# Two gated residual layers on one core: gate weights and first inputs in halves at the heads of both queues, another step order on all five engines

## The chip, the cores and the metric

The kernel runs on one core of a Trainium2 chip. TensorE (PE) multiplies, VectorE (DVE) and ScalarE (ACT) work on what it leaves in PSUM, GpSimd (POOL) works from SBUF to SBUF, and SyncE (SP) and ScalarE issue the transfers. The metric is the device time of one execution in microseconds (us).

## The reference, cut to what matters

```python
def layer0(v, q):                       # v: 32 x 32 x 256, q: 32 x 128
    q_emb = relu(q @ W3 + b3)           # the gate, 32 x 256
    x = (n * v + sum(v, axis=1)) * q_emb[:, None, :]
    return relu(x @ W2 + b2)

def layer1(v, q):
    qe = relu(q @ W3 + b3)
    pairs = (v[:, :, None, :] + v[:, None, :, :]) * qe[:, None, None, :]
    h = relu(einsum('nijd,de->nije', pairs, W1) + b1)
    x = sum(h, axis=2)
    return relu(x @ W2 + b2)

x = x + layer0(x, cond_1024)
x = x + layer1(x, cond_1024)
```

There are 32 batches of 32 rows, with 256 features. `layer1` sums, for each row, the relu of 32 pair sums; as the pair sum is symmetric, the kernel needs half of the pairs, and treats a row with itself apart.

## The kernel before, in words

The 32 batches are four groups of eight; a group is 256 rows, stored with features on the partitions (two halves of 128 features, k = 0 and 1). No loop is left on the device: each engine has one stream of steps, written out by hand, and semaphores join the streams. An engine runs its steps strictly in the written order, so a step that waits holds all that stand behind it.

**Head.** SP and ACT issue the loads. `q_pack` holds the condition, the bias columns and the two gate weights; `q_sb[:, 0:Q0]` (the condition, the columns and layer 0's gate weights) is the first transfer of SP (L222), group 0 of x the first of ACT (L298). PE runs dummy products (`warm`, L617) on a bfloat16 tile that POOL has filled with ones (L276), then `gates(0)`, two products of 128 columns (L621), then dummies, `gates(1)`, a dummy, and `lin0_first` (L645), the linear map of layer 0 for group 0, in two parts. In between ACT turns the gate products into `qe` (L303), DVE sums x over a batch's rows (`summed`, L399), mixes (`first_mixed`, `mixed`) and gates (`first_gated`) the input, and POOL makes x times gate (`gated`, L241). `layer0` (L441) is the residual step on DVE, `shifted` (L314) its bias on ACT.

**Middle.** Group 0 (`OWN`) goes through layer 1 on POOL and DVE: `own1_half` on PE and `own_rows` on ACT give `aT`, POOL builds 16 tiles of pairs (`pair`, L266, in order with `low_part` and one `gated1`), DVE adds them up (`add_up`, L468). Groups 1 to 3 go through PE: `lin1_half` (L661), `rows` on DVE (its output a2), `high_part` on ACT and `low_part` on POOL split it in two parts; then for each of 12 chunks k `pair_sums(k)` makes four strips of pair sums with a selection matrix (L698 for the high, L702 for the low part; L695 for chunk 0), `cut(k, s)` takes the relu of strip s on DVE or ACT (the table `ON_VECTOR`, L41, says which strips are DVE's), and `sum_pairs(k)` (L717) gathers them. `pair_sums(k)` writes the same four banks that the cuts of chunk k-1 read, and waits strip by strip. After four chunks a group is turned (`turns`, L726) and goes through `lin2_half` (L738).

**End.** `lin2_own`, `turns_end` and `lin2_end` (L766) are PE's last steps; `layer1_end(t)` (L523) waits until both feature halves of `lin2_end(t)` are done and then makes two pieces of y; SP stores each piece pair.

Of the kernel before, what the change touches and what calls it, by code (L numbers as in the profile page):

```python
# [875 lines left out]
```

## Time and profile before

| | |
|---|---|
| median of 3 runs | 60.63 us (60.34 to 60.8) |
| the profiled execution, own time | 60.83 us |
| its span in the trace | 59.0 us |
| instructions | 993 |

The profiled execution's own time is 1.8 us more than its span: what lies ahead of the first and behind the last traced instruction. Times in rows are counted from the start of the span. In the page, part 2 cuts the span in 40 slices of 1.475 us; a digit is the busy share of a slice in tenths. The chain of waits lists in order of time what the end of the kernel depended on, step by step.

### The profile page before, as it was taken

How to read it: one execution, taken by the hardware profiler on the slowest of the kernel's cores; microseconds unless marked ns; L12 is line 12 of the kernel's file. 1: busy time of each engine (PE TensorE's matmuls, PEld its weight loads, DVE VectorE, ACT ScalarE, POOL GpSimd, SP SyncE). 2: the span in 40 equal slices, each digit the busy share in tenths (PEclk: the TensorE clock that was granted, in tenths of full speed). 3: DMA queues.
4: the chain of work that ended last, by engine and by line, in shares of the span. 5: the costliest groups of instructions: out<-in, count | busy, mean ns of one | idle time of the engine just before them, and what ended most of it. 6: DMA issues, size and time to landing. Idle time of an engine off the chain costs nothing.

```text
span 59.0 us, 993 instructions
## 1 busy us (share of the span) xinstructions
PE 53.7 (91%) x331; PEld 29.7 (50%) x331; DVE 46.5 (79%) x80; ACT 32.5 (55%) x68; POOL 39.8 (67%) x30
## 2 busy tenths in 40 slices
PE   1995999998999999999999999999999999999800
PEld 0232787884883866242373333527163255289700
DVE  0000869899989949989997999999899998998630
ACT  0081169323822875569994498978769758104000
POOL 4000077900999999999599999999999999300000
PEclk9999999999999999999999999999999999999996
DMA  0589999300000000000000000000004000000572
GB/s 0 88 195 352 335 364 350 108 0 0 0 0 0 0 0 0 17 0 0 0 0 0 0 6 0 0 0 11 0 0 178 0 0 0 0 0 0 214 243 77
DMA packets 3236, 3.74 MB, mean 63 GB/s; under 512 B 288, under 2 KB 2208, under 8 KB 3232
## 3 DMA queue, kind: packets, MB, share of 16 engines
q1 hardware_dynamic: 2512, 2.51, 12.9%
q10 hardware_dynamic: 720, 1.18, 6.7%
q8 instruction: 2, 0.03, 0.2%
q14 instruction: 2, 0.02, 0.1%
HBM read 2.64 MB, written 1.05 MB: 63 GB/s over the span
## 4 chain that ended last, share of the span: by engine, by line
PE 83%; DMA 9%; DVE 2%; issue 1%; DVEq 1%
PE sum_ps L717 20%; PE z_ps L632 10%; PE z_ps L698 10%; PE turn_ps L632 9%; DMA q_sb<-q_pack_in 9%; PE lin_ps L632 7%; PE end_ps L671 7%; PE z_ps L702 4%; PE lin_ps L671 4%; PE lin_ps L619 2%; PE end_ps L626 2%; PE turn_ps L723 2%; PE z_ps L695 2%; PE end_ps L632 1%; PE turn_ps L626 1%
## 5 line engine op out<-in xcount | busy, mean ns | idle before, releaser
L271 POOL TENSOR_TENSOR pairs<-aT 128x1024 f32<-128x1024 f32 x16 | 30.1, 1916 | 2.9 <-ACT aT L327 2.9
L340 ACT ACTIVATE h<-z_ps 128x512 f32<-128x512 f32 x36 | 19.0, 598 | 7.9 <-PE z_ps L702 6.5
L470 DVE TENSOR_REDUCE pair_sum<-pairs 128x32 f32<-128x1024 f32 x16 | 18.8, 1208 | 0.0
L717 PE MATMUL sum_ps<-h,gather_sb 128*32 128x512 f32 x96 | 12.6, 604 | 0.0
L500 DVE TENSOR_SCALAR h<-z_ps 128x512 f32<-128x512 f32 x12 | 8.0, 684 | 1.2 <-PE z_ps L702 1.2
L245 POOL TENSOR_TENSOR xq<-x_sb,qe 128x512 f32<-128x512 f32 (+1 forms) x4 | 3.7, 941 | 6.8 <-ACT qe L310 6.4
L619 PE MATMUL lin_ps<-warm_sb 128*128 128x512 bf16 (+1 forms) x15 | 6.0, 549 | 1.3 <-POOL warm_sb L276 1.3
L698 PE MATMUL z_ps<-high,pick_r 32*128 32x512 f32 x44 | 6.5, 496 | 0.0
L698 PEld LDWEIGHTS z_ps<-high,pick_r 32*128 32x128 f32 x44 | 2.7, 181 | 6.4 <-ACT h L340 4.2
L702 PE MATMUL z_ps<-low,pick_r 32*128 32x512 f32 x44 | 5.2, 398 | 0.0
L534 DVE TENSOR_SCALAR neg_b<-q_sb 128x4 f32<-128x4 f32 x1 | 0.2, 170 | 5.8 <-DMA q_sb<-q_pack_in 5.8
L322 ACT ACTIVATE x1b<-x,q_sb 128x256 f32<-128x256 f32 x8 | 4.0, 517 | 0.9 <-DVE x L445 0.9
L632 PE MATMUL z_ps<-zT,wl_sb 128*128 128x256 f32 x16 | 4.3, 430 | 0.0
L263 POOL TENSOR_TENSOR low<-a,high 128x512 fp32r<-128x512 f32 x3 | 3.8, 1282 | 0.6 <-ACT high L332 0.6
L717 PEld LDWEIGHTS sum_ps<-h,gather_sb 128*32 128x32 f32 x96 | 2.1, 108 | 4.2 <-issue 2.7
L671 PE MATMUL end_ps<-wl_sb,uT 128*128 128x256 f32 x16 | 4.0, 390 | 0.2 <-DVE uT L452 0.2
L632 PEld LDWEIGHTS z_ps<-zT,wl_sb 128*128 128x128 f32 x16 | 3.7, 230 | 0.7
L671 PEld LDWEIGHTS end_ps<-wl_sb,uT 128*128 128x128 f32 x16 | 2.9, 189 | 1.9 <-issue 1.5
L619 PEld LDWEIGHTS lin_ps<-warm_sb 128*128 128x128 bf16 x15 | 2.0, 140 | 3.6 <-issue 2.2
L632 PE MATMUL turn_ps<-zT,wl_sb 128*128 128x256 f32 x16 | 3.8, 379 | 0.0
L632 PE MATMUL lin_ps<-x2T,wl_sb 128*128 128x256 f32 x12 | 3.6, 405 | 0.0
L316 ACT ACTIVATE xb<-x_sb,q_sb 128x256 f32<-128x256 f32 x8 | 3.5, 502 | 0.0
(64 smaller groups left out, 67.0 us busy)
## 6 DMA issues: line engine op xcount, KB each, us to landing
x_sb<-xT_in ACTq DMA_DIRECT2D x4, 256.0 KB, 7.0
wl_sb<-w_lin_in SPq DMA_DIRECT2D x3, 256.0 KB, 7.3
outT<-y SPq DMA_DIRECT2D x3, 256.0 KB, 2.3
pick_sb<-pick_in SPq DMA_DIRECT2D x1, 256.0 KB, 8.4
outT<-y SPq DMA_DIRECT2D x2, 128.0 KB, 2.2
q_sb<-q_pack_in SPq DMA_DIRECT2D x1, 149.0 KB, 5.0
q_sb<-q_pack_in ACTq DMA_DIRECT2D x1, 128.0 KB, 4.9
b_sb<-b_in SPq DMA_DIRECT2D x1, 128.0 KB, 8.2
```

Source lines behind the costliest of these rows:

```text
L263: nc.gpsimd.tensor_tensor(low[:, g, :], a2[:, g, :], high[:, g, :], ALU.subtract).then_inc(s_low[g], 1)
L271: nc.gpsimd.tensor_tensor(pairs[:, n % SLOTS, :, :], rows.unsqueeze(2).to_broadcast([P, N, N]), rows.unsqueeze(1).to_broadcast([P, N, N]), ...
L322: nc.scalar.activation(half(x1b, g, k), half(x1, g, k), ACT.Identity, bias=q_sb[:, at:at + 1]).then_inc(s_x1b[g], 1)
L340: nc.scalar.activation(h[:, k % RING * STRIPS + s, :], z_ps[s][:, :], ACT.Relu).then_inc(s_h_act, 1)
L470: nc.vector.tensor_reduce(pair_sum[:, n * N:(n + 1) * N], pairs[:, n % SLOTS, :, :], mybir.AxisListType.X, ALU.add, apply_absolute_value=T ...
L500: nc.vector.tensor_scalar(h[:, k % RING * STRIPS + s, :], z_ps[s][:, :], 0.0, None, ALU.max).then_inc(s_h_dve, 1)
L619: nc.tensor.matmul(lin_ps[:, 0:width], warm_sb[:, 0:P], warm_sb[:, 0:width], start=True, stop=True)
L632: mm = nc.tensor.matmul(out, wl_sb[:, n, k, k_out * P:(k_out + 1) * P], rhs[:, k, :], start=(k == 0), stop=(k == KD - 1))
L671: mm = nc.tensor.matmul(lin1_ps(g)[:, t * D:(t + 1) * D], uT[:, g, (k * PER + t) * P:(k * PER + t + 1) * P], wl_sb[:, 1, k, :], start=(k = ...
L698: nc.tensor.matmul(z_ps[s][:, :], pick_r[at, c, :], high[at, g, :], start=True, stop=False)
L702: nc.tensor.matmul(z_ps[s][:, :], pick_r[at, c, :], low[at, g, :], start=False, stop=True).then_inc(s_z, 1)
L717: mm = nc.tensor.matmul(sum_ps[s * N:(s + 1) * N, :], gather_sb[:, c, :], h[:, k % RING * STRIPS + s, :], start=(c == 0), stop=(c == CHUNK ...
```

## The change

- q_pack's first part is cut in two: the condition, the columns and the gate weights of half k = 0 stay first on SP; the gate weights of k = 1 are first on ACT. Group 0 of x is cut in its two feature halves, second on either queue. Layer 1's weights move from SP to ACT, group 2 of x from ACT to SP. ACT issues six transfers instead of five.
- The dummy products read a constant that the program's preamble fills, so POOL's tile and PE's wait for it are gone. There are nine of 512 and six of 128 columns ahead of `gates(0)` (eight and three before), four of 128 and one of 512 behind it (two of 512), and none later (two more before).
- `gates(0)` waits for its halves one by one, and ACT makes each half of `qe` as it comes. `gates(1)` stands between the two parts of `lin0_first`.
- `lin2_end` signals each feature half, into banks of its own, and `layer1_end` waits for each.
- The order of steps changes on PE, DVE, ACT and POOL, and `ON_VECTOR` gives other strips to DVE (12 of 48, as before).

```diff
-ON_VECTOR = [(0,), (1,), (3,), (), (0, 1), (3,), (2,), (), (2, 3), (1,), (1,), (3,)]
+ON_VECTOR = [(3,), (1,), (1,), (), (0, 3), (1,), (2,), (1,), (2,), (3,), (0,), (3,)]
...
-        def gates_ps(layer):
-            return (end_ps, turn_ps)[layer]
+        def gates_ps(layer, k):
+            return ((end_ps, z_ps[2]), (turn_ps, turn_ps))[layer][k][:, k * P:(k + 1) * P]
...
-        lin_end = [z_ps[2], z_ps[3]]
+        lin_end = [(z_ps[2], z_ps[3]), (sum_ps, z_ps[0])]
...
-            sp.dma_start(q_sb[:, 0:Q0], q_pack[:, 0:Q0]).then_inc(s_q[0], 16)
+            sp.dma_start(q_sb[:, 0:Q_HALF], q_pack[:, 0:Q_HALF]).then_inc(s_q[0], 16)
+            sp.dma_start(x_sb[:, 0, 0:GR], xT[:, 0, 0:GR]).then_inc(s_x[0], 16)
             weight(0)
-            weight(1)
+            sp.dma_start(x_sb[:, 2, :], xT[:, 2, :]).then_inc(s_x[2], 16)
...
-            nc.gpsimd.memset(warm_sb[:, :], 1.0).then_inc(s_warm, 1)
             gated(0, 1)
             gated(1)
+            gated(3)
             gated(2)
-            gated(3)
...
-            act.dma_start(x_sb[:, 0, :], xT[:, 0, :]).then_inc(s_x[0], 16)
-            act.dma_start(q_sb[:, Q0:], q_pack[:, Q0:]).then_inc(s_q[1], 16)
-            for g in (1, 2, 3):
-                act.dma_start(x_sb[:, g, :], xT[:, g, :]).then_inc(s_x[g], 16)
+            act.dma_start(q_sb[:, Q_HALF:Q0], q_pack[:, Q_HALF:Q0]).then_inc(s_q[1], 16)
+            act.dma_start(x_sb[:, 0, GR:], xT[:, 0, GR:]).then_inc(s_x0b, 16)
+            act.dma_start(q_sb[:, Q0:], q_pack[:, Q0:]).then_inc(s_q[2], 16)
+            act.dma_start(x_sb[:, 1, :], xT[:, 1, :]).then_inc(s_x[1], 16)
+            act.dma_start(wl_sb[:, 1, :, :], w_lin[1].rearrange("(k p) e -> p k e", p=P)).then_inc(s_wl[1], 16)
+            act.dma_start(x_sb[:, 3, :], xT[:, 3, :]).then_inc(s_x[3], 16)
...
-                last.then_inc(s_qe, 1)
+                    act.wait_ge(s_qe_ps, KD * layer + k + 1 if layer == 0 else KD * (layer + 1))
+                    nc.scalar.activation(qe[:, layer, k, :], gates_ps(layer, k)[:, 0:BATCHES],
+                                         ACT.Relu, bias=bias, scale=1.0 + layer).then_inc(s_qe, 1)
...
+            def summed0(k):
+                dve.wait_ge(s_x0b if k else s_x[0], 16)
+                nc.vector.tensor_reduce(x_sum(0)[:, k * GB:(k + 1) * GB],
+                                        half(x_sb, 0, k).rearrange("p (m i) -> p m i", i=N),
+                                        mybir.AxisListType.X, ALU.add).then_inc(s_x_sum[0], 1)
...
             def layer1_end(t):
-                dve.wait_ge(s_lin2[LAST], t + 1)
                 dve.wait_ge(s_x1b[LAST], KD)
                 for k in range(KD):
-                    nc.vector.scalar_tensor_tensor(out=rows_of(y, LAST, t)[:, k, :],
-                                                   in0=lin_end[t][:, k * P:(k + 1) * P],
+                    dve.wait_ge(s_lin2[LAST], t * KD + k + 1)
+                    nc.vector.scalar_tensor_tensor(out=rows_of(y, LAST, t)[:, k, :], in0=lin_end[t][k][:, 0:P],
...
+            summed0(0)
+            summed0(1)
             first_mixed()
+            columns()
             first_gated()
...
-            warm(8)
-            warm(3, P)
+            warm(9)
+            warm(6, P)
             gates(0)
-            warm(2)
-            gates(1)
+            warm(4, P)
             warm(1)
             lin0_first(0)
+            gates(1)
             lin0_first(1)
             lin0_half(1, 0)
             lin0_half(1, 1)
             own1_half(0)
-            warm(1)
+            own1_half(1)
             lin1_half(1, 0)
             lin1_half(1, 1)
             lin0_half(2, 0)
             lin0_half(2, 1)
             pair_sums(0)
-            own1_half(1)
```

PE's stream, the head. Before (L619 dummies, L626 gates, L632 linear maps, L671 `lin1_half`):

```order
L619 MATMUL lin_ps<-warm_sb 128x512 x8
L619 MATMUL lin_ps<-warm_sb 128x128 x3
L626 MATMUL end_ps<-q_sb 128x128 x2
L619 MATMUL lin_ps<-warm_sb 128x512 x2
L626 MATMUL turn_ps<-q_sb 128x128 x2
L619 MATMUL lin_ps<-warm_sb 128x512
L632 MATMUL z_ps<-zT,wl_sb 128x256 x8
L632 MATMUL turn_ps<-uT,wl_sb 128x256 x2
L619 MATMUL lin_ps<-warm_sb 128x512
L671 MATMUL end_ps<-wl_sb,uT 128x256 x4
```

The same place now (L666 dummies, L674 gates, L679 linear maps, L718 `lin1_half`):

```order
L666 MATMUL lin_ps<-const-bfloat16-1.0 128x512 x9
L666 MATMUL lin_ps<-const-bfloat16-1.0 128x128 x6
L674 MATMUL end_ps<-q_sb 128x128
L674 MATMUL z_ps<-q_sb 128x128
L666 MATMUL lin_ps<-const-bfloat16-1.0 128x128 x4
L666 MATMUL lin_ps<-const-bfloat16-1.0 128x512
L679 MATMUL z_ps<-zT,wl_sb 128x256 x2
L674 MATMUL turn_ps<-q_sb 128x128 x2
L679 MATMUL z_ps<-zT,wl_sb 128x256 x6
L679 MATMUL turn_ps<-uT,wl_sb 128x256 x2
L679 MATMUL lin_ps<-uT,wl_sb 128x256 x2
L718 MATMUL end_ps<-wl_sb,uT 128x256 x4
```

Layer 1's gate products moved behind the first part of the linear map, and `own1_half(1)` (the row into `lin_ps`) took the place of the last dummy.

PE's stream in the middle, from `sum_pairs(2)` on. Before (L717 `sum_pairs`, L698 and L702 `pair_sums`, L723 turns):

```order
L717 MATMUL sum_ps<-h,gather_sb 32x512 x4
L671 MATMUL end_ps<-wl_sb,uT 128x256 x4
L698 MATMUL z_ps<-high,pick_r 128x512 x4
L702 MATMUL z_ps<-low,pick_r 128x512 x4
L717 MATMUL sum_ps<-h,gather_sb 32x512 x4
L698 MATMUL z_ps<-high,pick_r 128x512 x4
L702 MATMUL z_ps<-low,pick_r 128x512 x4
L717 MATMUL sum_ps<-h,gather_sb 32x512 x4
L723 MATMUL turn_ps<-id_sb,x 128x128 x4
```

Now (L763 `sum_pairs`, L744 and L748 `pair_sums`, L769 turns):

```order
L763 MATMUL sum_ps<-h,gather_sb 32x512 x4
L718 MATMUL end_ps<-wl_sb,uT 128x256 x2
L744 MATMUL z_ps<-high,pick_r 128x512 x4
L748 MATMUL z_ps<-low,pick_r 128x512 x4
L763 MATMUL sum_ps<-h,gather_sb 32x512 x4
L744 MATMUL z_ps<-high,pick_r 128x512 x4
L748 MATMUL z_ps<-low,pick_r 128x512 x4
L769 MATMUL turn_ps<-id_sb,x 128x128 x4
L763 MATMUL sum_ps<-h,gather_sb 32x512 x4
L744 MATMUL z_ps<-high,pick_r 128x512 x4
L748 MATMUL z_ps<-low,pick_r 128x512 x4
L718 MATMUL end_ps<-wl_sb,uT 128x256 x2
```

The second half of `lin1_half(3, ...)` moved from ahead of `pair_sums(4)` to behind `pair_sums(6)`, and the turns from behind to ahead of `sum_pairs(4)`.

POOL's stream, the middle. Before (pairs, `low_part(1)`, `gated1(3)` into uT, `low_part(2)`, `low_part(3)`):

```order
L271 TENSOR_TENSOR pairs<-aT 128x1024 x2
L263 TENSOR_TENSOR low<-a,high 128x512
L271 TENSOR_TENSOR pairs<-aT 128x1024 x3
L251 TENSOR_TENSOR uT<-x,qe 128x512
L271 TENSOR_TENSOR pairs<-aT 128x1024
L263 TENSOR_TENSOR low<-a,high 128x512
L271 TENSOR_TENSOR pairs<-aT 128x1024 x5
L263 TENSOR_TENSOR low<-a,high 128x512
L271 TENSOR_TENSOR pairs<-aT 128x1024 x5
```

Now:

```order
L272 TENSOR_TENSOR pairs<-aT 128x1024 x2
L264 TENSOR_TENSOR low<-a,high 128x512
L272 TENSOR_TENSOR pairs<-aT 128x1024 x4
L252 TENSOR_TENSOR uT<-x,qe 128x512
L264 TENSOR_TENSOR low<-a,high 128x512
L272 TENSOR_TENSOR pairs<-aT 128x1024 x4
L264 TENSOR_TENSOR low<-a,high 128x512
L272 TENSOR_TENSOR pairs<-aT 128x1024 x6
```

`gated1(3)` has one pair tile more ahead of it, and `low_part(3)` one less.

## Rows read from the trace of the kernel before

**Rows 1.** The page, parts 1 and 2: busy time, and digits of slices.

```profile
PE 53.7 (91%) x331; PEld 29.7 (50%) x331; DVE 46.5 (79%) x80; ACT 32.5 (55%) x68; POOL 39.8 (67%) x30
...
PEclk9999999999999999999999999999999999999996
```

**Rows 2.** The chain of waits in order of time: start us, us, what.

```profile
0.74 5.05 DMA q_sb<-q_pack_in
...
9.19 4.10 PE z_ps L632 x16
...
14.60 1.97 PE end_ps L671 x8
...
22.82 1.06 PE lin_ps L671 x4
...
29.28 1.92 PE end_ps L671 x8
...
32.87 0.87 PE z_ps L698 x4
...
41.01 0.57 PE z_ps L698 x3
...
42.81 0.80 PE z_ps L698 x3
...
45.43 0.44 PE z_ps L698 x3
...
49.89 1.85 PE sum_ps L717 x16
```

**Rows 3.** Timeline of PE, the head: start us, us, engine line op tiles xcount.

```profile
1.31 3.91 PE L619 MATMUL lin_ps<-warm_sb 128*128 128x512 bf16 x11 [1.31 <-POOL warm_sb L276]
5.83 1.22 PE L626 MATMUL end_ps<-q_sb 128*128 128x128 f32 x4 [0.60 <-DMA q_sb<-q_pack_in]
8.98 1.71 PE L632 MATMUL z_ps<-zT,wl_sb 128*128 128x256 f32 x4
10.26 1.29 PE L632 MATMUL z_ps<-zT,wl_sb 128*128 128x256 f32 x5
13.11 1.03 PE L632 MATMUL turn_ps<-uT,wl_sb 128*128 128x256 f32 x4
```

**Rows 4.** Transfers by time of issue: the three that matter, KB, us from issue to landing.

```profile
x_sb<-xT_in ACTq DMA_DIRECT2D x1, 256.0 KB, 4.9
q_sb<-q_pack_in SPq DMA_DIRECT2D x1, 149.0 KB, 5.0
x_sb<-xT_in ACTq DMA_DIRECT2D x1, 256.0 KB, 6.6
```

**Rows 5.** Timeline of DVE, ACT and POOL.

```profile
1.65 1.53 ACTq L301 DMA_DIRECT2D x_sb<-xT_in  x3
6.75 0.43 DVE L417 SCALAR_TENSOR_TENSOR sum_ps<-x_sb,sum_ps 128x256 f32<-128x256 f32 x1
7.09 0.47 ACT L310 ACTIVATE qe<-end_ps,q_sb 128x32 f32<-128x32 f32 x2 [2.38 <-PE end_ps L626]
7.67 0.42 DVE L426 TENSOR_TENSOR zT<-sum_ps,qe 128x256 f32<-128x256 f32 x1 [0.49 <-ACT qe L310]
8.37 1.05 POOL L245 TENSOR_TENSOR xq<-x_sb,qe 128x512 f32<-128x512 f32 x1
9.76 0.69 DVE L435 SCALAR_TENSOR_TENSOR zT<-xq,sum_ps 128x512 f32<-128x512 f32 x1
31.89 1.29 DVE L500 TENSOR_SCALAR h<-z_ps 128x512 f32<-128x512 f32 x2 [0.42 <-PE z_ps L702]
39.38 1.29 POOL L263 TENSOR_TENSOR low<-a,high 128x512 fp32r<-128x512 f32 x1
49.57 2.34 DVE L470 TENSOR_REDUCE pair_sum<-pairs 128x32 f32<-128x1024 f32 x2
55.93 0.61 DVE L527 SCALAR_TENSOR_TENSOR y<-z_ps,neg_b,x1b 128x128 f32<-128x128 f32 x2 [0.28 <-PE z_ps L632]
```

More of the change, by code:

```diff
@@ L113, in build @@
         s_x = per_group("s_x_in")
-        s_q = [sem(f"s_q{layer}") for layer in range(2)]
+        s_q = [sem(f"s_q{part}") for part in range(3)]
+        s_x0b = sem("s_x0b")
         s_wl = [sem(f"s_wl{n}") for n in range(3)]
@@ L283, in _ @@
             low_part(1)
-            for n in range(2, 5):
-                pair(n)
+            pair(2)
+            pair(3)
+            pair(4)
+            pair(5)
             gated1(3)
-            pair(5)
             low_part(2)
-            for n in range(6, 11):
-                pair(n)
+            pair(6)
+            pair(7)
+            pair(8)
+            pair(9)
             low_part(3)
-            for n in range(11, UNITS):
-                pair(n)
+            pair(10)
+            pair(11)
+            pair(12)
+            pair(13)
+            pair(14)
+            pair(15)
             own_sum(0)
@@ L332, in high_part, with cut @@
                 nc.scalar.copy(high[:, g, :], a2[:, g, :]).then_inc(s_high[g], 1)
-            def cut(k, *strips):
-                for s in strips:
-                    assert on_scalar(k, s)
-                    act.wait_ge(s_z, STRIPS * k + s + 1)
-                    if k >= RING:
-                        act.wait_ge(s_sum, k - RING + 1)
-                    nc.scalar.activation(h[:, k % RING * STRIPS + s, :], z_ps[s][:, :],
-                                         ACT.Relu).then_inc(s_h_act, 1)
+            def cut(k, s):
+                assert on_scalar(k, s)
+                act.wait_ge(s_z, STRIPS * k + s + 1)
+                if k >= RING:
+                    act.wait_ge(s_sum, k - RING + 1)
+                nc.scalar.activation(h[:, k % RING * STRIPS + s, :], z_ps[s][:, :], ACT.Relu).then_inc(s_h_act, 1)
             def turned(g):
@@ L383, in _ @@
-            high_part(3)
-            cut(6, 0, 1, 3)
-            shifted1(2, 1)
-            cut(7, 0, 1, 2, 3)
-            cut(8, 0, 1)
-            shifted1(3, 0)
-            cut(9, 0, 2, 3)
-            turned(2)
-            cut(10, 0, 2, 3)
+            cut(0, 0)
+            cut(0, 1)
+            cut(0, 2)
+            shifted1(2, 0)
+            shifted1(2, 1)
+            cut(1, 0)
+            cut(1, 2)
+            cut(1, 3)
+            cut(2, 0)
+            cut(2, 2)
+            cut(2, 3)
@@ new lines, in _ @@
+            high_part(2)
+            cut(3, 0)
+            cut(3, 1)
+            cut(3, 2)
+            cut(3, 3)
+            cut(4, 1)
+            cut(4, 2)
+            cut(5, 0)
+            cut(5, 2)
+            cut(5, 3)
+            turned(1)
+            shifted1(3, 0)
+            cut(6, 0)
+            cut(6, 1)
+            cut(6, 3)
+            high_part(3)
+            cut(7, 0)
+            cut(7, 2)
+            cut(7, 3)
+            shifted1(1, 1)
+            cut(8, 0)
+            cut(8, 1)
@@ L392, in _ @@
+            cut(8, 3)
+            cut(9, 0)
+            cut(9, 1)
+            cut(9, 2)
+            turned(2)
+            cut(10, 1)
+            cut(10, 2)
+            shifted1(0, 1)
+            cut(10, 3)
+            cut(11, 0)
+            cut(11, 1)
+            cut(11, 2)
+            turned_end(0)
             shifted1(3, 1)
-            cut(11, 0, 1, 2)
-            turned_end(0)
             turned_end(1)
@@ L546, in _ @@
             gated_sum(1)
+            mixed(1)
+            layer0(0, 0)
             gate_copy()
-            mixed(1)
-            summed(2)
-            dve.wait_ge(s_cols, 3)
-            layer0(0, 0)
             layer0(0, 1)
@@ L801, in _ @@
             lin1_half(3, 0)
-            lin1_half(3, 1)
             pair_sums(4)
```

173 lines of the change are left out of this document (83 added, 90 removed).

## The prediction

> **What bounds the kernel now.** I read the page first: PE is busy 91% of the span, DVE 79%, and no other engine comes near [rows 1]. A busy PE can be one that is fed late or works slowly, so the chain of waits comes next: it waits 5.05 us for the first transfer of SP, then runs on PE almost to the end [rows 2]. So the kernel is a wait for the gate weights and then one long PE stream, and the change is worth what it takes from the wait and from the stream's idle places.
>
> The stream is slow in its first part. The page's clock row shows full speed from the start [rows 1], but the pace of the products says otherwise. The eleven dummies, 8 x 512 + 3 x 128 = 4480 columns, take 3.91 us, the last one's way through the array among it [rows 3]: 1.2 columns a ns, so TensorE runs at 1.2 GHz, the lower of its two levels. Each float32 product is two instructions, and the four from 8.98 end 1.71 us later, some 0.43 apart, while the five from 10.26 take 1.29, some 0.22 apart: the clock rises to 2.4 GHz at about 10.35. PE had been without work from 5.02 to 5.83 and worked without a gap from 5.83 until the rise.
>
> The chain's middle is a row of blocks of known length. Linear halves cost 0.86 us each (four instructions 0.216 apart, [rows 3]), and 1.06 where they stand alone behind strips or sums: 0.20 for the switch of weights [rows 2]. A block of four strips costs 0.44 for its high part (45.43); 0.87, 0.57 and 0.80 at 32.87, 41.01 and 42.81 are waits: 0.43 + 0.13 + 0.36 = 0.92 us in all [rows 2].
>
> DVE is the second bound. Its two last sums of pairs end at 51.91 [rows 5], while PE's last gathering ends at 51.74 [rows 2]: at the end both are due together. What the head wins counts only if DVE and POOL come earlier too.
>
> **The change, part by part.**
>
> *First transfers.* q_pack's 149 KB and group 0 of x, 256 KB, share the engines and land at 5.79 and 5.6 [rows 4]. Now 85 KB and 64 KB stand at the two heads. The bound below is no gain (5.79): the wait may be start-up, not bytes. The bound above: 256 KB less ahead of the last byte. In 6.6 us from its issue at 1.65 group 1 landed, at 8.25 [rows 4, 5], that is 2.65 us after group 0's 5.6, with q's second part, 128 KB, ahead of it on its own queue and about as much again on the other: 768 KB, or 290 KB per us, so 0.9 us (4.9). I take 5.2, between the two: most of 5.05 us is not bytes. The x halves carry the same bytes behind more pieces and land at 5.6 to 6.0; I take 5.9. Here the rows show only transfers that were whole. [...]
>
> *Dummies.* POOL's fill (1.31 at its end, [rows 3]) is off the way; PE can begin when the queues do, 0.74 [rows 2], and 9 x 0.427 + 6 x 0.107 = 4.5 us of dummies last until 5.3, past the landing at 5.2. The hole of 0.8 us before `gates(0)` closes.
>
> *Gates.* Products to `qe`: 7.09 - 5.83 = 1.26 us, then 0.47 on ACT [rows 3, 5]. From 5.24 the second half is in PSUM at 6.5 and `qe` at 6.8, against 7.56. ACT's `shifted(0, 0)` ahead of it (0.5 us from 5.9) ends at 6.4, in time. DVE: two half sums of some 0.35 from 5.9, mix 0.35, three columns 0.23: `first_gated` can start at 7.2 and is done at 7.6, against 8.09 [rows 5]. DVE, no longer ACT, is last there.
>
> *Start of the linear map.* Before 8.98, behind `gates(1)` and a dummy; now 7.6 to 7.7. ACT's sixth issue (0.5 us, [rows 5]) delays only the table load and the first activation, which end near 5.2, ahead of the first use.
>
> *The clock.* This decides most. Before, work without a gap from 5.83 was followed by the rise at 10.35. Now PE works from 0.75 with a hole of about 0.4 before 7.6 at most, so I expect the rise well before 7.6; then all of the linear map runs at 2.4 GHz. The Trainium skill ("TensorE: Matmul & The Clock Gate", Part 1) says that the default state is throttled and activity releases it; the trace agrees as far as it goes. No rule is needed for the bounds: rise as late as 10.35, or before the linear map.
>
> *Up to `lin1_half(1, ...)`.* At full clock `lin0_first(0)` 0.86 to 8.5, `gates(1)` 0.45 to 8.95, `lin0_first(1)` to 9.8. Then group 1 is late: its x lands at about 8.0 (a little earlier, since less stands ahead of it), POOL gates it in 1.05, DVE mixes it in 0.69: 9.85. `lin0_half(1, ...)` 1.73 to 11.6. DVE meanwhile makes `layer0` and `gated1` of group 0 by 11.5, so `own1_half(0)` and `(1)` follow to 13.35, and `lin1_half` starts there. Before it started at 14.60 with `own1_half(1)`, 0.86, still owed. Gain: 14.60 + 0.86 - 13.35 = 2.1 us.
>
> *Middle.* `lin1_half(3, 1)` stands alone: 2 x 1.06 against 1.92, a loss of 0.2. The waits: at `pair_sums(5)` DVE has two cuts (1.29 us) against one gathering (1.0) as before, and 0.43 stays. Chunk 8 had two strips on DVE and now has one; chunk 9's wait (0.36) goes. `low_part(3)` has one pair tile less ahead of it, chunk 8's wait (0.13) goes. New small ones: `lin0_half(3, 0)` waits for `layer0(2, 1)`, `pair_sums(4)` for the four cuts on ACT, `pair_sums(6)` with 1.6 us between it and `pair_sums(5)`, `pair_sums(11)` for DVE's cut of strip 0, some 0.1 each. So 0.92 becomes 0.8: gain 0.1. DVE: its sums follow `aT`, which comes 1.5 us earlier; walking its list with the spacings of the rows, the two last sums end at 49.8 or 49.9, with PE's last gathering at 49.5.
>
> *End.* The last two pieces of y took 0.61 behind the last product; the first of them now runs beside it, the last alone takes 0.35: gain 0.26.
>
> **The sum.** 2.1 - 0.2 + 0.1 + 0.26 = 2.3 us. 60.83 (the profiled execution's own time) - 2.3 = 58.5. That execution is 0.2 us above the median of 60.63; I do not lower the forecast for it, since DVE's end is 0.3 behind PE's in my walk.
>
> **The rivals.**
>
> 1. *The clock rises where it did.* For it: I don't know what raises it, and the hole before 7.6 is there. Then `lin0_first(0)` runs 7.65 to 9.35, `gates(1)` to 10.2, `lin0_first(1)` to 11.1, group 1 to 12.8, both own halves to 14.6: head gain 14.60 + 0.86 - 14.6 = 0.85, not 2.1. Sum 1.0, time 59.8. Against it: the work begins half a us earlier and the hole before the gates closes. Chance 0.17.
> 2. *The middle gives part back.* DVE had few idle places, and PE now asks for the cuts 2 us earlier; one more cut late by the 1.13 us of a sum of pairs standing ahead of it, once or twice with partial overlap, costs 0.8: 59.3. For it: PE's walk meets DVE within 0.1 us at chunks 2, 5 and 11. Chance 0.13.
> 3. *The first pieces land no earlier* (the halves do nothing for the start). `gates(0)` at 5.8 and the halves of x at 6.2: `qe` at 7.4, `first_gated` at 7.9, and the hole before the gates is 0.5 again, so that the clock rises as before. Linear map from 8.0 in place of 8.98, `gates(1)` 0.85 behind it; the own halves end at 15.0: head gain 0.45, sum 0.6, time 60.2. [...] Chance 0.12.
> 4. *Slower: POOL stands before `low_part(3)`.* It waits for `high_part(3)`, that for `rows(3)`, that for `lin1_half(3, 1)`, now behind `pair_sums(6)`; six pair tiles (before five) stand behind it, 6 x 1.88 + 1.23 = 12.5 us, then one sum of pairs, 1.2. DVE's last sum must end by 51.9 as before, so `low_part(3)` may start at 38.2 at the latest; each us beyond is a us at the end. Before it started at 39.38 with five behind it [rows 5]. In my walk it starts at 35.8 (37 under rival 1). Two us late in rival 1, with cut, rows and high part in a row each behind a late step, gives 39.0: 61.6. Chance 0.05.
>
> The forecast's own case has 0.50, from 58.0 to 59.1; 0.03 is left for less than 58, if the waits at chunks 5 and 4 go too.
>
> **The numbers.** The range runs from 57.9 (all waits of the middle gone) to 60.1 (rival 1 with its bounds), leaving out rival 4 and most of rival 3. About 1%, 0.6 us, can be told from no change: faster means below 60.0. Faster: 0.50 + 0.03 + 0.13, rival 1 with 0.14 of its 0.17 and rival 3 with 0.02 of its 0.12, so 0.82. Same: 0.03 of rival 1 and 0.09 of rival 3, 0.12. Slower: rival 4 and 0.01 of rival 3, 0.06.
>
> **What would show it.** Transfers: `gates(0)`'s first instruction at about 5.24, and no idle ahead of it. Clock: linear map instructions 0.22 apart from the first. Head: `lin0_first(0)` near 7.65, `lin1_half(1, 0)` near 13.35. Middle: strips at `pair_sums(5)` with a wait of 0.43 and no other above 0.2; POOL's `low_part(3)` before 38.2. End: one piece of y behind the last product. The prediction is wrong if the four instructions of the first linear map are 0.43 apart, if the first gate product starts at 5.8, or if DVE's last sum ends after 51.

## The result and the profile after

| | before | after |
|---|---|---|
| median, measured together | 60.48 us | 58.89 us (58.81 to 59.50, 4 runs) |
| ratio to before | | 0.975, 95% interval 0.971 to 0.980 |
| the profiled execution, own time | 60.83 us | 59.50 us |
| its span | 59.0 us | 57.7 us |
| `lin1_half(1, 0)` starts | 14.60, `own1_half(1)` still owed | 14.51, nothing owed |
| `lin2_own` starts | 51.67 | 50.48 |

The kernel is 1.6 us faster by the medians. The forecast was 58.5 (57.9 to 60.1). Medians here and below are of all executions of a kernel, but ratios leave out executions in a slower state, which matters for two kernels: with few dummies six of ten are left, with a median of 60.50, and with the order alone two of four, 59.56 and 58.86. From trace to trace the gain is 1.33 us, and two landmarks on PE divide it. In the head, `own1_half(1)` (0.86 where it stands now) is done and `lin1_half(1, 0)` starts 0.09 earlier: 0.95. From there to `lin2_own` it took 37.07 us before and takes 35.97 now, 1.10 less, of which 0.86 is that same own half: 0.24. Where the half stood before, alone, it cost 1.06 (at 22.82 in [rows 2]); counted so, the head gains 1.15 and the middle 0.04. Behind `lin2_own`, 0.1 is left.

The page (part 1) reads like [rows 1]: PE still leads, with 2.4 us less of busy time; DVE's share has risen from 79 to 81%.

```profile
PE 51.3 (89%) x336; PEld 27.9 (48%) x336; DVE 46.7 (81%) x81; ACT 32.7 (57%) x68; POOL 39.2 (68%) x29
```

Transfers of after by form: KB, and us from issue to landing. The first two were issued at 0.74, the halves of x at 1.17 and 1.18.

```profile
q_sb<-q_pack_in SPq DMA_DIRECT2D x1, 85.0 KB, 2.3
q_sb<-q_pack_in ACTq DMA_DIRECT2D x1, 64.0 KB, 2.4
x_sb<-xT_in SPq DMA_DIRECT2D x1, 128.0 KB, 4.1
x_sb<-xT_in ACTq DMA_DIRECT2D x1, 128.0 KB, 4.4
```

Both gate pieces are there at 3.1, where the one piece of [rows 4] came at 5.79. The halves of x come at 5.3 and 5.6, about where the whole came.

Timeline of after, the head (start us, us, engine line op, tiles, in brackets the idle time before and what ended it):

```profile
0.77 4.09 PE L666 MATMUL lin_ps<-const-bfloat16-1.0 128*128 128x512 bf16 x15 [0.77 <-PEq L912]
...
4.08 1.28 ACT L361 ACT_TABLE_LOAD   x1 [4.08 <-issue]
...
4.70 0.44 PE L674 MATMUL end_ps<-q_sb 128*128 128x128 f32 x2
...
5.89 0.27 ACT L319 ACTIVATE qe<-end_ps,q_sb 128x32 f32<-128x32 f32 x1
...
7.09 1.10 PE L679 MATMUL z_ps<-zT,wl_sb 128*128 128x256 f32 x4 [1.28 <-DVE zT L468]
...
8.93 0.69 DVE L437 TENSOR_REDUCE sum_ps<-x_sb 128x16 f32<-128x512 f32 x1 [1.31 <-DMA x_sb<-xT_in]
9.03 1.05 POOL L246 TENSOR_TENSOR xq<-x_sb,qe 128x512 f32<-128x512 f32 x1 [1.93 <-issue]
...
10.96 1.99 PE L679 MATMUL z_ps<-zT,wl_sb 128*128 128x256 f32 x8 [1.45 <-DVE zT L477]
```

The gate weights wait 1.6 us for nothing: the dummies hold PE to 4.70, ACT's table load, behind six issues, ends at 5.36, and `qe` comes at 5.89. The first four instructions of the linear map take 1.10 us, where the four at 8.98 took 1.71 [rows 3]: they run at 2.4 GHz from the first. Then PE waits 1.45 us for group 1, whose x landed at 8.9.

The chain of waits of after (start us, us, what):

```profile
3.12 6.97 DMA x_sb<-xT_in
...
10.96 1.99 PE z_ps L679 x8
12.95 0.86 PE turn_ps L679 x4
13.81 0.86 PE lin_ps L679 x4
14.68 1.73 PE end_ps L718 x8
...
28.25 1.06 PE end_ps L718 x4
29.31 0.59 PE z_ps L744 x4
...
31.13 0.71 PE z_ps L744 x4
...
44.10 0.58 PE z_ps L744 x3
...
54.84 0.35 DVE y L570
```

It starts with group 1's x where [rows 2] starts with the gate weights; both own halves stand in a row (12.95, 13.81). Against the 0.44 that the high part of a block takes without a wait, the three blocks of strips at 29.31, 31.13 and 44.10 wait 0.15 + 0.27 + 0.14 = 0.56 us, where before it was 0.92. `lin1_half(3, ...)` stands alone at 28.25 and costs 1.06; its second half does the same later.

### The profile page after: what moved, and what is told of

Its sections match the earlier page's. It is cut to its first block, busy times and chain, and to the rows that moved or that the text cites. A ratio compares the mean times of both kernels' runs of the same rounds, so it can differ in the third digit from the quotient of the medians.

```text
span 57.7 us, 1007 instructions
## 1 busy us (share of the span) xinstructions
PE 51.3 (89%) x336; PEld 27.9 (48%) x336; DVE 46.7 (81%) x81; ACT 32.7 (57%) x68; POOL 39.2 (68%) x29
## 3 DMA queue, kind: packets, MB, share of 16 engines
HBM read 2.64 MB, written 1.05 MB: 64 GB/s over the span
## 4 chain that ended last, share of the span: by engine, by line
PE 75%; DMA 12%; ACTq 4%; DVE 2%; issue 1%; DVEq 0%
PE sum_ps L763 20%; DMA x_sb<-xT_in 12%; PE turn_ps L679 12%; PE z_ps L744 9%; PE lin_ps L679 7%; PE end_ps L718 7%; PE z_ps L679 5%; PE z_ps L748 4%; PE lin_ps L718 4%; PE turn_ps L769 2%; PE z_ps L741 2%; PE end_ps L679 1%; DVE y L570 1%; DVE zT L477 1%; ACTq L308 1%; PE sum_ps L679 1%
## 5 line engine op out<-in xcount | busy, mean ns | idle before, releaser
L763 PE MATMUL sum_ps<-h,gather_sb 128*32 128x512 f32 x96 | 12.6, 603 | 0.0
L679 PE MATMUL z_ps<-zT,wl_sb 128*128 128x256 f32 x16 | 4.1, 390 | 2.7 <-DVE zT L477 1.5
L744 PEld LDWEIGHTS z_ps<-high,pick_r 32*128 32x128 f32 x44 | 2.7, 181 | 7.7 <-ACT h L349 4.5
L744 PE MATMUL z_ps<-high,pick_r 32*128 32x512 f32 x44 | 6.1, 496 | 0.0
L666 PE MATMUL lin_ps<-const-bfloat16-1.0 128*128 128x512 bf16 (+1 forms) x20 | 4.7, 396 | 0.8 <-PEq L912 0.8
L442 DVE TENSOR_REDUCE sum_ps<-x_sb 128x8 f32<-128x256 f32 x2 | 0.8, 424 | 5.3 <-DMA x_sb<-xT_in 5.3
L748 PE MATMUL z_ps<-low,pick_r 32*128 32x512 f32 x44 | 5.0, 394 | 0.0
L679 PEld LDWEIGHTS z_ps<-zT,wl_sb 128*128 128x128 f32 x16 | 2.8, 190 | 3.7 <-DVE zT L477 1.9
L718 PE MATMUL end_ps<-wl_sb,uT 128*128 128x256 f32 x16 | 4.2, 392 | 0.0
L763 PEld LDWEIGHTS sum_ps<-h,gather_sb 128*32 128x32 f32 x96 | 2.1, 108 | 3.9 <-issue 2.4
L679 PE MATMUL turn_ps<-zT,wl_sb 128*128 128x256 f32 x16 | 3.9, 386 | 0.0
L679 PE MATMUL lin_ps<-x2T,wl_sb 128*128 128x256 f32 x12 | 3.7, 414 | 0.0
L718 PEld LDWEIGHTS end_ps<-wl_sb,uT 128*128 128x128 f32 x16 | 2.9, 189 | 1.5 <-issue 1.2
```

What stands on the lines that cost most here:

```text
L666: nc.tensor.matmul(lin_ps[:, 0:width], nc.const_aps.tensor(1.0, (P, P), BF16), nc.const_aps.tensor(1.0, (P, width), BF16), start=True, sto ...
L679: mm = nc.tensor.matmul(out, wl_sb[:, n, k, k_out * P:(k_out + 1) * P], rhs[:, k, :], start=(k == 0), stop=(k == KD - 1))
L718: mm = nc.tensor.matmul(lin1_ps(g)[:, t * D:(t + 1) * D], uT[:, g, (k * PER + t) * P:(k * PER + t + 1) * P], wl_sb[:, 1, k, :], start=(k = ...
L744: nc.tensor.matmul(z_ps[s][:, :], pick_r[at, c, :], high[at, g, :], start=True, stop=False)
L748: nc.tensor.matmul(z_ps[s][:, :], pick_r[at, c, :], low[at, g, :], start=False, stop=True).then_inc(s_z, 1)
L763: mm = nc.tensor.matmul(sum_ps[s * N:(s + 1) * N, :], gather_sb[:, c, :], h[:, k % RING * STRIPS + s, :], start=(c == 0), stop=(c == CHUNK ...
```

## Experiments

Ratios are to the kernel before, measured together with each kernel; its medians were 60.64 (first four kernels), 60.45 (next four), 60.67 (next three) and 60.37 (the last). "Starts" are those of `lin0_first(0)`, `lin0_half(1, 0)`, `lin1_half(1, 0)` and `lin2_own` in the profiled execution.

**The changed kernel again.**

> The changed kernel once more, with a second profile. Theory A (landings differ from run to run): the profiled execution was 0.6 us slower than the other three because group 1's x landed at 8.9; here median 58.8 to 59.0, and a profile of 58.9 would show that landing near 8.3. Theory B (the landing order is fixed, the 0.6 is elsewhere): the landing is again at 8.9 whatever the time.

Measured: 58.98 us (58.86 to 59.02), ratio 0.973 (0.968 to 0.977). Starts: 7.61, 10.22, 13.78, 50.01. Group 1's x landed at 8.15, not 8.9, and the hole before it was 0.20, not 1.45:

```profile
8.19 0.69 DVE L437 TENSOR_REDUCE sum_ps<-x_sb 128x16 f32<-128x512 f32 x1 [0.19 <-DMA x_sb<-xT_in]
...
10.22 1.99 PE L679 MATMUL z_ps<-zT,wl_sb 128*128 128x256 f32 x8 [0.20 <-DVE zT L477]
```

The own times of the two executions differ by 59.50 - 59.02 = 0.48 us, and the landing is where the traces part. The head of this one gains 14.60 + 0.86 - 13.78 = 1.68 us.

**Group 1's x on SP, group 2's on ACT.**

```diff
-            sp.dma_start(x_sb[:, 2, :], xT[:, 2, :]).then_inc(s_x[2], 16)
+            sp.dma_start(x_sb[:, 1, :], xT[:, 1, :]).then_inc(s_x[1], 16)
```

> Groups 1 and 2 of x change places: group 1 is fourth on SP, group 2 on ACT. Theory A (PE waits for group 1's x between 9.3 and 11.0): it lands at about 7.8 instead of 8.9, lin0_half(1, 0) starts 1.0 us earlier, time 58.0 to 58.3. Rival (DVE and POOL are the bound, or queue positions do not set the landing): the hole on PE moves behind lin1 or stays, time within 0.3 of 58.9.

Measured: 58.91 us (58.65 to 59.12), ratio 0.970 (0.964 to 0.976); x of group 1 issued at 2.13, landed at 8.2. The fourth place on SP is worth no more than the fourth on ACT.

**The gate weights whole again, first on SP.**

```diff
-            sp.dma_start(q_sb[:, 0:Q_HALF], q_pack[:, 0:Q_HALF]).then_inc(s_q[0], 16)
+            sp.dma_start(q_sb[:, 0:Q0], q_pack[:, 0:Q0]).then_inc(s_q[0], 16)
...
-            act.dma_start(q_sb[:, Q_HALF:Q0], q_pack[:, Q_HALF:Q0]).then_inc(s_q[1], 16)
```

> Layer 0's gate weights in one transfer of 149 KB at the head of SP, ACT begins with the second half of x. Theory A (the small first pieces pass before the slow stretch of the queues): the gate weights land 1.5 us or more later, at 4.5 to 5.8, x at 5.3 to 5.6 as now; the gates are then last and the time is 59.3 to 59.7. Rival (the x halves and group 1's x bound the head anyway): within 0.2 of 58.9.

Measured: 58.67 us (58.32 to 59.19), ratio 0.969 (0.961 to 0.976); the profiled execution is its slowest, 59.19. The piece landed at 4.4, ahead of the dummies' end, and `gates(0)` began where it did before. In the profiled execution SP's half of x came late (6.3), and the linear map with it:

```profile
4.80 0.44 PE L673 MATMUL end_ps<-q_sb 128*128 128x128 f32 x2
...
8.53 1.10 PE L678 MATMUL z_ps<-zT,wl_sb 128*128 128x256 f32 x4 [2.61 <-DVE zT L467]
```

Cutting the gate weights buys nothing in the time (58.67 against 58.98 of the repeat). The Trainium skill ("DMA: Bandwidth & Descriptors", Rules for kernel authors) says of two transfers to disjoint halves of the partitions that they serialise, as both use the same 16 engines, and are not worth making. The halves here are cut by columns and each covers all 128 partitions, so that only the reason bears on them, and not the rule; the times agree, though the landing itself did move, from 3.7 us behind its issue for 149 KB to 2.3 for 85.

**Two dummies only, none behind the gates.**

```diff
-            warm(9)
-            warm(6, P)
+            warm(2)
             gates(0)
-            warm(4, P)
-            warm(1)
```

> Two dummy products of 512 columns ahead of the gates instead of nine and six small ones, and none behind. All else as in the change. Theory A (work without a hole raises the clock): the clock rises after 10 us instead of 4.1, the first linear map goes at 0.43 per instruction, time 59.9 to 60.4. Rival (the head waits for x of group 1, so a slow clock before 11 us costs nothing): within 0.3 of 58.9 if the clock is up by 11.

Measured: 60.69 us (59.82 to 61.38, 10 runs), ratio 0.996 (0.991 to 1.002). Starts: 7.75, 11.95, 15.41, 51.36.

```profile
7.75 2.05 PE L679 MATMUL z_ps<-zT,wl_sb 128*128 128x256 f32 x4 [3.42 <-DVE zT L468]
...
10.44 3.40 PE L679 MATMUL z_ps<-zT,wl_sb 128*128 128x256 f32 x12
```

The linear map starts within 0.15 us of where it did in the repeat, and its four instructions are 0.43 apart instead of 0.22. `lin1_half(1, 0)` is 15.41 - 13.78 = 1.63 us later, nearly all of it by pace, and by the ratios 0.996 against 0.973 the gain of the change is gone. So the changed kernel needs an early clock. But this is not the clock of the kernel before: there it rose at about 10.35 [rows 3], and here at about 11.8 (three more instructions of the twelve from 10.44 are slow). The 1.45 us between, run at half pace, cost an estimated 0.7 us that the kernel before does not pay, so this run does not show what the new order is worth with the old clock.

**The constant dummies alone, in the kernel before.** Nine of 512 and six of 128 columns on the constant in place of POOL's tile, and ACT's first activation reads a constant too; nothing else is changed.

> The kernel before, but its dummy products ahead of the gates read the constant and are nine of 512 and six of 128 columns; nothing else changes. Theory A (the clock is most of the gain): the work begins at 0.77, the clock is up by 7 us at the latest instead of 10.35, the first linear map runs at full pace, and the time falls by 0.8 to 1.3 us, to 59.3 to 59.8. Rival (before, the stream of DVE and the landing of group 1's x set the start of lin0_half(1, 0), and the head gains nothing without new transfers): within 0.3 of 60.6.

Measured: 60.50 us (60.06 to 60.91, 10 runs), ratio 1.001 (0.997 to 1.004). Starts: 7.29, 10.21, 13.87 (with the own half owed), 50.92; its profiled execution, 60.06, is the fastest of the ten. The clock was up in it for the whole linear map (eight instructions from 7.29 take 1.89 us), and yet no gain is left in the median. An early clock is not enough by itself.

**The old transfers in the changed kernel.** q_pack's first part whole on SP, then both weights; x 0, q_pack's rest and x 1 to 3 on ACT.

> The changed kernel with the transfers of the kernel before: q_pack's first part whole at the head of SP, group 0 of x whole at the head of ACT, layer 1's weights third on SP, groups 1 to 3 of x on ACT. Theory A (what bounds the head is group 1's x, which lands at about 8.2 in either order): 59.0 to 59.4. Rival (the halves at the heads are worth what the prediction put on them): 59.6 or more.

Measured: 58.93 us (58.89 to 59.05), ratio 0.975 (0.970 to 0.979). Starts: 7.76, 10.40, 13.96, 49.91. The gate weights landed at 5.3, `gates(0)` started at 5.42 after a hole of 0.74, and nothing was lost.

**The old end in the changed kernel.** `lin2_end` signals once a half of rows; `layer1_end` waits for both feature halves.

> The changed kernel with the end of the kernel before: lin2_end signals once for both feature halves, into one bank, and layer1_end makes both pieces behind it. Theory A (two pieces of y in a row behind the last product): 0.26 us slower, 59.2. Rival (the four signals and the switch of banks cost as much as they hide): 58.9 to 59.0.

Measured: 59.22 us (58.89 to 59.52), ratio 0.979 (0.973 to 0.984), 0.29 above the kernel with the old transfers, measured together; the intervals overlap. The last two pieces of y stand behind the last product together, as in [rows 5]; from the start of `lin2_own` to the end of the last piece it is 4.99 us here and 4.71 in the repeat of the changed kernel:

```profile
54.41 0.61 DVE L570 SCALAR_TENSOR_TENSOR y<-z_ps,neg_b,x1b 128x128 f32<-128x128 f32 x2 [0.28 <-PE z_ps L679]
```

**The old order in the changed kernel.** The transfers, the dummies, the head's first steps and the end are new; from `lin0_half(1, 0)` on PE, and on the other engines throughout (DVE's first five steps apart), steps and `ON_VECTOR` are those of before. Two places of it, DVE's list and PE's:

```diff
+            gate_copy()
...
+            summed(2)
...
-            gate_copy()
...
-            summed(2)
```

```diff
             own1_half(0)
-            own1_half(1)
+            warm(1)
             lin1_half(1, 0)
```

> The changed kernel (head, transfers, dummies, end), but ON_VECTOR and the order of the steps of all four engines from lin0_half(1, 0) on as in the kernel before, its dummy ahead of lin1_half(1, 0) too. Theory A (own1_half(1) in place of the dummy fills a hole of 0.46, the cuts' waits change by 0.1): 0.2 to 0.6 slower, 59.2 to 59.5. Rival (the new order is needed to keep a head gain, since DVE and POOL would give it back at the end): 59.9 or more.

Measured: 60.20 us (59.91 to 60.80, 10 runs), ratio 0.997 (0.993 to 1.001). Starts: 7.37, 10.40, 14.06 (with the own half owed), 51.12. Timeline of the old order, DVE and PE:

```profile
10.27 0.69 DVE L430 TENSOR_REDUCE sum_ps<-x_sb 128x16 f32<-128x512 f32 x1
10.40 1.99 PE L672 MATMUL z_ps<-zT,wl_sb 128*128 128x256 f32 x8 [0.62 <-DVE zT L470]
10.86 0.87 DVE L482 SCALAR_TENSOR_TENSOR x<-z_ps,neg_b,xb 128x256 f32<-128x256 f32 x2
...
13.17 0.74 DVE L489 SCALAR_TENSOR_TENSOR uT<-x,sum_ps 128x256 f32<-128x256 f32 x2
13.47 0.38 PE L659 MATMUL lin_ps<-const-bfloat16-1.0 128*128 128x512 bf16 x1
...
14.06 1.97 PE L711 MATMUL end_ps<-wl_sb,uT 128*128 128x256 f32 x8 [0.21 <-DVE uT L489]
```

The same places with the new order, in the kernel with the old transfers, where `lin0_half(1, 0)` starts at the same 10.40:

```profile
10.26 0.48 DVE L486 SCALAR_TENSOR_TENSOR x<-z_ps,neg_b,xb 128x256 f32<-128x256 f32 x1
10.40 1.99 PE L676 MATMUL z_ps<-zT,wl_sb 128*128 128x256 f32 x8 [0.23 <-DVE zT L474]
...
12.83 0.74 DVE L493 SCALAR_TENSOR_TENSOR uT<-x,sum_ps 128x256 f32<-128x256 f32 x2
13.09 1.03 PE L676 MATMUL lin_ps<-uT,wl_sb 128*128 128x256 f32 x4
...
13.96 1.89 PE L715 MATMUL end_ps<-wl_sb,uT 128*128 128x256 f32 x8
```

In the old order DVE sums group 2 (10.27) ahead of its first residual step (10.86 instead of 10.26). Group 1's `uT`, ready at 13.91, is what PE waits for, and a dummy and 0.21 us of idle stand where the new list has the second own half. That half then costs 1.06 us by itself later. From 10.40 on the new order reaches `lin2_own` 1.21 us earlier; the medians differ by 1.27. Of the 1.21 us, 1.06 is this half and 0.10 the earlier start of `lin1_half(1, 0)`. The rest of the new order, all the moves of the middle and `ON_VECTOR` among it, leaves 0.05 up to `lin2_own`.

**The old dummies in the changed kernel.** POOL's tile, PE's wait for it, eight of 512 and three of 128 columns, two of 512 behind the gates.

> The changed kernel with the dummies of the kernel before: POOL fills the tile, PE waits for it, eight of 512 and three of 128 columns ahead of the gates, two of 512 behind, none small. Theory A (the clock's early rise comes from dummies without a hole, and PE now has its gate weights when the dummies end): the clock still rises before 7.5 and the time is 58.9 to 59.2. Rival (the half microsecond and the small dummies are what raises it): the clock rises at 8.5 or later, 59.6 to 60.2.

Measured: 58.98 us (58.83 to 59.64), ratio 0.977 (0.969 to 0.985). Starts: 8.01, 10.64, 14.20. The dummies ran at 1.2 GHz throughout (3.91 us, as in [rows 3]), the gates followed without a gap at 5.02, and the linear map ran at 2.4 GHz:

```profile
8.01 1.10 PE L682 MATMUL z_ps<-zT,wl_sb 128*128 128x256 f32 x4 [0.98 <-DVE zT L472]
```

**The new order and end with the old dummies and the old transfers.**

> Only the new order of steps, the new ON_VECTOR, gates(1) inside lin0_first and the new end; transfers and dummies as in the kernel before. Theory A (the new order is needed for the gain and carries about 1.3 us of it; the clock rises late): 59.3 to 59.8. Rival 1 (the clock's early rise is what the order lets through, without it nothing): 60.3 or more. Rival 2 (order alone is the whole gain): 58.9 to 59.1.

Measured: 59.75 us (58.86, 59.56, 59.94, and 60.15 profiled), ratio 0.979 (0.968 to 0.990). The mean granted clock of the profiled execution was 0.97. Its page shows the clock falling in slices 6 to 8, and the timeline shows the pace:

```profile
PEclk9999965699999999999999999999999999999999
```

```profile
1.31 3.56 PE L667 MATMUL lin_ps<-warm_sb 128*128 128x512 bf16 x11 [1.31 <-POOL warm_sb L278]
...
7.92 2.04 PE L679 MATMUL z_ps<-zT,wl_sb 128*128 128x256 f32 x4 [1.61 <-DVE zT L469]
...
10.61 3.05 PE L679 MATMUL z_ps<-zT,wl_sb 128*128 128x256 f32 x12
```

The eleven dummies took 3.56 us here, so the clock was up before they ended; it was down again from 7.92 to about 11.2. Starts: 7.92, 11.77, 15.22, 51.16. So even with a slow clock through most of the linear map this execution reaches `lin2_own` 0.51 us ahead of the one of before. One execution of the four, 58.86, was as fast as the changed kernel, all four are below the 60.67 of the kernel before, and the interval of the ratio ends at 0.990. The new order, with the new end, pays without the new transfers and the new dummies, by an amount that four executions from 58.86 to 60.15 do not fix.

**Another balance of the transfers.** Layer 0's weights and group 1's x in halves, one on each queue, ahead of q_pack's second part; the rest on SP; `qe` ahead of ACT's first `shifted`.

```diff
-            weight(0)
...
+            sp.dma_start(wl_sb[:, 0, 0, :], w_lin[0][0:P, :]).then_inc(s_wl[0], 16)
+            sp.dma_start(x_sb[:, 1, 0:GR], xT[:, 1, 0:GR]).then_inc(s_x[1], 16)
...
+            act.dma_start(wl_sb[:, 0, 1, :], w_lin[0][P:D, :]).then_inc(s_wl[0], 16)
+            act.dma_start(x_sb[:, 1, GR:], xT[:, 1, GR:]).then_inc(s_x[1], 16)
             act.dma_start(q_sb[:, Q0:], q_pack[:, Q0:]).then_inc(s_q[2], 16)
```

> A version meant to beat the change: layer 0's weights and group 1's x go in halves too, one half on each queue, ahead of layer 1's gate weights; layer 1's weights and groups 2 and 3 of x go on SP behind them, so ACT issues five transfers; ACT makes the gates ahead of shifted(0, 0), POOL gates group 2 ahead of group 3. Theory A (lin0_half(1, 0) waits for group 1's x, which lands when about 1150 KB have gone; now 920 KB go ahead): that landing falls from 8.2 to about 7.6, and the time by 0.4 to 0.7, to 58.2 to 58.5. Rival (halves cost as much in small packets as the order brings): 58.8 to 59.1.

Measured: 58.42 us (58.27 to 58.70), ratio 0.967 (0.961 to 0.973): 0.56 below the kernel with the old dummies, measured together. Starts: 7.50, 10.07, 13.52, 49.48. Group 1's x was complete at 7.65, but now q_pack's second part is late and `gates(1)` waits for it:

```profile
8.66 0.71 PE L676 MATMUL turn_ps<-q_sb 128*128 128x128 f32 x4
...
9.21 2.76 PE L681 MATMUL z_ps<-zT,wl_sb 128*128 128x256 f32 x12
```

**The same with `gates(1)` behind `lin0_first(1)`.**

> The version with layer 0's weights and group 1's input in halves ahead of the second part of q_pack, now with gates(1) on PE behind lin0_first(1). If the head of that version was held by the late landing of the second part of q_pack (8.6) at gates(1), lin0_first(1) starts at once behind lin0_first(0), lin0_half(1, 0) starts at about 9.7 in place of 10.07 and the own halves at 11.5 in place of 11.8: median 58.1 to 58.2 against 58.42. Rival: the own halves wait for DVE's uT, which needs the gates of layer 1 (then copied about 0.3 later), so that lin1_half(1, 0) starts at 13.5 as before and the median stays at 58.4; DVE then shows an idle place ahead of the copy of the gates or PE a wait for uT.

Measured: 58.56 us (58.35 to 58.88, 6 runs), ratio 0.970 (0.965 to 0.975). Starts: 7.17, 9.42, 13.40, 49.34. `lin0_half(1, 0)` is 0.65 us earlier, and of it 0.12 is left at `lin1_half(1, 0)`, since DVE's copy of layer 1's gates came late and PE waited for `uT`:

```profile
10.18 0.23 DVE L450 COPY sum_ps<-qe 128x64 f32<-128x64 f32 x1 [0.44 <-ACT qe L321]
...
11.60 1.10 PE L681 MATMUL turn_ps<-uT,wl_sb 128*128 128x256 f32 x4 [0.20 <-DVE uT L498]
```

The rival held: the time is that of the version before it. The two ratios are 0.967 and 0.970, against 0.975 and 0.973 of the changed kernel, but `gates_whole` has 0.969 and `x1_on_sp` 0.970; all these intervals overlap, so that a gain, 0.3 to 0.5 us by the medians, is not shown.

## Why it is faster

| order | kernel | clock up in the profiled execution | median | own time of that execution | `lin2_own` starts |
|---|---|---|---|---|---|
| old | before | at 10.35 | 60.4 to 60.7 | 60.83 | 51.67 |
| old | constant dummies | before the linear map | 60.50 | 60.06 | 50.92 |
| old | all else new | before the linear map | 60.20 | 60.17 | 51.12 |
| new | two dummies | at 11.8 | 60.69 | 60.34 | 51.36 |
| new | order and end alone | early, lost again, up at 11.2 | 59.75 | 60.15 | 51.16 |
| new | with old transfers | before the linear map | 58.93 | 58.89 | 49.91 |
| new | with old dummies | before the linear map | 58.98 | 59.12 | 50.14 |
| new | the change, twice | before the linear map | 58.89, 58.98 | 59.50, 59.02 | 50.48, 50.01 |

The whole gain needs both parts: without the new order 1.27 us of it are lost, without an early clock 1.4 (by the ratios) to 1.7 us (by the medians), the latter with a clock that rises even later than before.

What each part pays alone is not the same. The early clock in the old order gains 0.55 to 0.75 us at `lin2_own` from trace to trace, but nothing or 0.25 us in the medians. The new order, with the new end but the old dummies and transfers, gains 0.9 us in the medians.

What the order does can be read in one place. From `lin1_half(1, 0)` to `lin2_own` the three kernels with the old order need 37.05 to 37.07 us and the kernel with the old transfers 35.95; 1.06 of the difference is `own1_half(1)`, which the old order has still to do. The new one does it in the head, where PE waits for DVE's `uT` anyway. That wait is no effect of a fast clock. It stands in the trace of the kernel before too, behind a dummy:

```profile
13.98 0.38 PE L619 MATMUL lin_ps<-warm_sb 128*128 128x512 bf16 x1
14.60 1.97 PE L671 MATMUL end_ps<-wl_sb,uT 128*128 128x256 f32 x8 [0.25 <-DVE uT L452]
```

From these rows an estimate for this one step with the old clock: 0.86 us of own half from 13.98 end at 14.84, 0.24 behind 14.60, and save 1.06 later, so some 0.8 us. No run moves this step alone, so that its share, and that of DVE's new list, is read from traces and not shown by a run.

For the clock either of two parts of the change was enough, each in one profiled execution: early gate weights, which close the hole behind old dummies, or dummies that start at 0.77 and reach to 5, which bridge it.

## The prediction, step by step

- *First transfers.* "I take 5.2", bounds 4.9 to 5.79: missed, they landed at 3.1. The lower bound came from transfers of 128 and 256 KB farther back. It cost the forecast nothing, since the dummies of the same change stand in front of the gates until 4.70, and ACT's table load in front of `qe`. That these early bytes matter was wrong: the old transfers give 58.93.
- *Gates and start of the linear map.* `qe` complete at 6.34 (forecast 6.8), `lin0_first(0)` at 7.09 and 7.61 (7.65). About right; in the first trace layer 0's weights ended the wait, with DVE just ahead.
- *Clock.* Right, 0.22 apart from the first instruction. Its price in the new kernel was forecast as 2.1 - 0.85 = 1.25 us for a rise at 10.35. The run with two dummies paid 1.63 for a rise at 11.8; less the 0.7 estimated for the 1.45 us between, that is 0.9.
- *Up to `lin1_half(1, ...)`.* The term that failed most: 2.1 forecast, 0.95 in the first trace, 1.68 in the repeat. The step is "its x lands at about 8.0": it landed at 8.9 and 8.15. From landing to `lin0_half(1, 0)` it took 2.07 us where 1.85 was taken (8.15 to 10.22): POOL's 1.05 and DVE's 0.69 are right, and the hand-overs between the engines were put too low. The term also counts the owed own half at 0.86, though the forecast's own rows have it alone for 1.06 at 22.82 [rows 2]; with 1.06 it would have been 2.3, and the miss at `lin1_half(1, 0)` itself, 13.35 against 14.51 and 13.78, is 1.16 and 0.43.
- *Whose gain it is.* Of the 2.1 the forecast booked 0.86 to the own half in the dummy's place and 14.60 - 13.35 = 1.25 to transfers and clock. The first is the part that the runs bear out: with the order of before 0.25 us of 1.6 is left (60.20 against 60.45). The second did not come by itself, as in the medians an early clock with the old order gains 0.25 us at most. That transfers earn part of it is wrong, as the old transfers give 58.93.
- *Middle.* Forecast -0.2 + 0.1 = -0.1; measured +0.24 in the first trace and -0.02 in the repeat, and 0.04 and -0.22 with the owed half at its 1.06. The lone `lin1_half` costs its 0.2. In the first trace the waits are 0.56, with 0.27 at `pair_sums(5)` where 0.43 was forecast; in the repeat the 0.43 stands there as forecast, and `pair_sums(4)` is late too, by 0.06, behind POOL's `low_part(2)`. The other small waits forecast, at chunks 6 and 11, did not come; one of 0.14 at chunk 10 did. Chain of waits of the repeat:

```profile
28.76 0.50 PE z_ps L744 x3
...
30.50 0.87 PE z_ps L744 x4
```

- *End.* Forecast 0.26. Between two kernels measured together it is 0.29, from medians whose intervals overlap, and 0.28 between two traces (4.99 and 4.71). But the new order needs 0.1 us more from `lin2_own` to `lin2_end` (2.37 against 2.27), which the forecast left out, and from before to after 0.1 us is left.
- *Rivals.* The clock rival (59.8) named a condition that matters; few dummies give 60.69, worse than its price, as there the clock rose at 11.8 and not at 10.35, and less the estimated 0.7 they come near it. The rival that the middle gives part back (59.3) did not come: its waits are 0.56 us in the first trace and 0.63 in the repeat, where before they were 0.92. The transfer rival (60.2) was wrong as a mechanism: with gates at 5.42, behind a hole of 0.74, the clock was up before the linear map and the time was 58.93. POOL's `low_part(3)` ran at 36.85, ahead of the 38.2 from which it would decide, and DVE's last sums ended at 50.95:

```profile
36.85 1.27 POOL L264 TENSOR_TENSOR low<-a,high 128x512 fp32r<-128x512 f32 x1 [0.29 <-ACT high L342]
```

```profile
48.62 2.33 DVE L514 TENSOR_REDUCE pair_sum<-pairs 128x32 f32<-128x1024 f32 x2
```

The sum was 2.3 us. From trace to trace it is 1.33, with a head 1.15 short and a middle 0.34 better; in the repeat it is 60.83 - 59.02 = 1.81, with a head 0.4 short. Between the medians it is 1.59, 0.7 short. The time is only 0.4 off (58.9 against 58.5), because the sum began at 60.83, 0.35 above the median of 60.48. So it is in part luck that the time lies as near, and the forecast did not know what earns it: it took the 1.25 us of transfers and clock as theirs alone, and two sizes that it left out, 0.2 of the owed half and 0.1 at the end, partly cancel.

What stays open: why the constant dummies in the old kernel gain 0.7 us at `lin1_half(1, 0)` from trace to trace (13.87 against 14.60) and nothing in the median. The traces are of its fastest execution and of one of the slower ones of before; the other executions have none, so when the clock rose in them is not known. Nor is it shown why the clock fell in the one execution of the order alone: in the repeat of the changed kernel PE was idle nearly as long ahead of the linear map (1.57 against 1.61 us) and the clock stayed up.

## What to carry to other kernels

Look for a place where an engine waits or runs a dummy, and for one of its own steps that stands alone later and could stand there: here that was nearly all that a new order of steps brought, and the place could be read in the trace of before. Price such a move and a clock that rises earlier with each other, and test each without the other: the gains of two removals (1.27 and 1.4 to 1.7 us) add up to more than the whole (1.6), so neither is the share of its part. When a run takes the clock away, compare the time of its rise with that of the kernel before. Check what holds a consumer (dummies, a table load) before making its transfer earlier.

## What the runs showed of the hardware

- Small transfers at the heads of both queues landed 2.3 to 2.6 us behind their issue (85 and 64 KB), in every run that had them; 149 KB at the same place took 3.7 to 5.0, and the 128 KB halves of group 0's x behind the small pieces 4.0 to 5.1. So of the 5.05 us of [rows 2] more than half went with the bytes at the two heads and not with start-up; the forecast had taken 0.6 of it for bytes.
- The landing of one transfer in the fourth place varied by 0.75 us (8.15 and 8.9) between two executions of one kernel, more than the medians of most variants tried here differ by.
- The clock can fall again in the head: up before 4.9, down from 7.92, up at about 11.2 (the order alone). The page's clock row shows that fall, but not the 1.2 GHz before the first rise, which only the pace of the products shows. The Trainium skill ("TensorE: Matmul & The Clock Gate", Part 1) says that the number of slow products varies from run to run and that the rise costs under 1% of a typical span; here the rise came at 4.1 and 4.6 in two executions of one kernel, and one as late as 11.8 cost 1.4 to 1.7 us of 59, over 2%.
